# Column sums from one product, weights in chunks, and another order of transfers around the first attention step

**Profiler page.** The page is one execution under the profiler, slowest core; times in us unless marked ns, Lnnn a source line. Parts: engine busy times, 40 slices in busy tenths (PEclk is TensorE's granted clock), DMA queues, the critical chain, the costliest instruction groups (busy, mean ns, idle before and its releaser), DMA issues. The chain is left out here.

```text
span 1807.3 us, 35135 instructions
## 1 busy us (share of the span) xinstructions
PE 1651.0 (91%) x11986; PEld 1587.1 (88%) x11986; DVE 1246.5 (69%) x3748; ACT 937.3 (52%) x1912; POOL 678.2 (38%) x664
## 2 busy tenths in 40 slices
PE   7999799999999999999999999999998628888885
PEld 6999689999999999999999999999998628777874
DVE  5678356777777777777777777777777746665663
ACT  1345345555555555555555655555554515554553
POOL 0345112133322233333232333323233225887787
PEclk9999899999999999999999999999999859998997
DMA  5965321242222322222222222222214235776775
GB/s 221 330 203 182 91 53 41 57 141 73 68 59 55 78 75 63 69 69 60 53 78 75 63 69 69 64 52 75 76 55 111 78 105 106 123 125 111 115 125 70
DMA packets 199830, 170.98 MB, mean 95 GB/s; under 512 B 88414, under 2 KB 186952, under 8 KB 198984
## 3 DMA queue, kind: packets, MB, share of 16 engines
q1 hardware_dynamic: 162104, 126.12, 25.7%
q0 software_dynamic: 28512, 33.33, 10.7%
q10 hardware_dynamic: 9040, 9.29, 1.7%
HBM read 92.32 MB, written 70.52 MB: 90 GB/s over the span
## 5 line engine op out<-in xcount | busy, mean ns | idle before, releaser
L1755 POOL DMA_INDIRECT out<-m_ys,m_pl x152 | 239.1, 1573 | 86.3 <-issue 43.3
L1013 ACT ACTIVATE qk<-fr 128x384 f32<-128x384 f32 x276 | 135.1, 492 | 140.8 <-PE fr L805 140.7
L1178 POOL DMA_INDIRECT m_pay<-pz,idx x138 | 136.8, 992 | 141.4 <-issue 137.9
L1157 POOL TENSOR_TENSOR rstd<-ve,mhalf 128x3 f32<-128x3 f32 x46 | 41.3, 898 | 390.1 <-DVE ve L115 390.1
L497 PE MATMUL acc<-wk,xb 128*128 128x194 f32 x784 | 144.4, 339 | 6.0 <-DMA xb<-in_xw 3.7
L857 PE MATMUL bk<-wo,o_hi 96*128 96x384 f32 x483 | 142.8, 359 | 0.0
L844 PEld LDWEIGHTS bk<-bd,v 128*96 128x96 f32 x1104 | 130.3, 166 | 11.3 <-DVE bd L1261 6.3
L1474 DVE SCALAR_TENSOR_TENSOR logit<-lg,pos 32x256 f32<-32x256 f32 x276 | 115.8, 420 | 35.0 <-DMA pos<-rel_d 20.5
L844 PE MATMUL bk<-bd,v 128*96 128x128 f32 x1104 | 134.3, 276 | 6.0 <-DVE bd L1261 6.0
L899 PE MATMUL bk<-lin,hT 128*128 128x192 f32 x828 | 138.4, 326 | 0.8 <-ACT hT L1017 0.8
L497 PEld LDWEIGHTS acc<-wk,xb 128*128 128x128 f32 x784 | 132.1, 195 | 7.1 <-DMA xb<-in_xw 4.1
(11 more groups left out here) (312 smaller groups left out, 4911.8 us busy)
## 6 DMA issues: line engine op xcount, KB each, us to landing
xb<-in_xw SPq DMA_DIRECT2D x49, 512.0 KB, 4.1
m_pl<-m_pay SPq DMA_DIRECT2D x152, 130.0 KB, 2.5
rel_d<-relp SPq DMA_DIRECT2D x69, 252.0 KB
qk<-qk SPq DMA_DIRECT2D x276, 48.0 KB, 1.9
pos<-rel_d SPq DMA_DIRECT2D x69, 128.0 KB, 4.9
h<-hs SPq DMA_DIRECT2D x23, 288.0 KB, 3.9
hres<-hs SPq DMA_DIRECT2D x23, 288.0 KB, 3.2
out<-hres SPq DMA_DIRECT2D x23, 288.0 KB, 3.0
```

What stands on the lines that cost most here:

```text
L1013: act.activation(out, inp, func, **kw).then_inc(front_free, 1)
L1178: pool.indirect_dma_start(pay[:, :], bass.IndirectOffsetOnAxis(ap=idx[:, t, slot:slot + 1], axis=0), pz[:, u, t, :], None).then_inc(scat, 16)
L1755: pool.indirect_dma_start(out[:, :], bass.IndirectOffsetOnAxis(ap=pl[:, n % PL, IDX:IDX + 1].bitcast(U32), axis=0), ys[:, n % YS, :], None ...
```

**Timings so far.**

| | before |
|---|---|
| median of the timed runs | 1806.36 us |
| profiled execution, its time and span | 1809.23 us, span 1807.3 us |
| TensorE matmul busy | 1651.0 us, 91% |
| VectorE busy | 1246.5 us, 69% |
| ScalarE busy | 937.3 us, 52% |
| granted TensorE clock, whole span | 0.96 |
| TensorE busy and granted clock, 20 to 30 us | 6.96 of 10 us, 0.80 |
| TensorE busy, 60 to 110 us and 110 to 160 us | 46.55 and 47.97 of 50 us |
| TensorE busy and granted clock, 200 to 220 us | 9.33 of 20 us, 0.76 |
| TensorE busy and granted clock, 220 to 240 us | 14.65 of 20 us, 0.64 |

**Task.**

```python
def reference(x, txt, ...):
    t = patches(concat([x] + [shift(x, s) for s in four_shifts]))      # (32, 196, 3840)
    tn = (t - mean(t)) * rsqrt(var(t) + 1e-5) * ln_gamma + ln_beta
    h = einsum('bnp,pd->bnd', tn, W) + b                               # d = 192
    h = concat([h, txt], axis=1)                                       # 273 tokens
    a = layernorm(h)
    q, k, v = [einsum('tbf,hfa->bhta', a, w) for w in (w_q, w_k, w_v)] # 8 heads of 96
    logits = einsum('bhqa,bhka->bhqk', q, k) / 96 ** 0.5 + relative_positions(q, rel_emb)
    o = einsum('bhta,haf->tbf', einsum('bhqk,bhka->bhqa', softmax(logits), v), w_o)
    y = layernorm(a + o)
    h = h + layernorm(y + (relu(y @ lin1.T + b1) @ lin2.T + b2))
    return h + experts(layernorm(h))          # gate, 2 of 8 experts, and a shared one
```

**Modification.** The beta product gets two columns instead of one, and so yields the sums for gamma and for beta; two products with a selecting matrix spread them over the partitions, and a third adds the bias. Each fold has its own signal, and the first tile waits fold by fold. The q, k, v and feed-forward weights are loaded in eight chunks of 384 columns, at tiles 6, 10, ... 34, each with its own wait; the splits move from tiles 21, 24, ... to 11, 15, ..., and the small pieces of work of the first step move by some tiles. The last patch store goes between the moves of the first step, the ten constants go behind the read-back, and their splits into step 1.

```diff
-        loads = [(raw_a[:, 0:QKV], "wqkv_a"), (raw_b[:, 0:QKV], "wqkv_b"), (raw_a[:, QKV:], "lin1_a"),
-                 (raw_b[:, QKV:], "lin1_b2"), (raw_o[:, :, :], "wo"), (raw_q[:, :, :], "wq_t"), (raw_r[:, :, :], "rel")] + att.loads
+        loads = [(raw_q[:, :, :], "wq_t"), (raw_r[:, :, :], "rel"), (raw_o[:, :, :], "wo")] + att.loads
-        LOAD, SPLIT, PACE, REL, WO, ROWS_IN = 8, 21, 3, 26, 45, 30
+        LOAD, SPLIT, PACE, REL, ROWS_IN, WO = 6, 11, 4, 31, 30, 42
+        landed = lambda k: (w_in[k % 5], 16 + 32 * (k // 5 + 1))
 ...
         # SyncE, patch tiles
-                for dst, name in loads[n - LOAD:n - LOAD + 1] if n >= LOAD else []:
+                k, rest = divmod(n - LOAD, PACE)
+                if rest == 0 and 0 <= k < len(chunks):
+                    _, _, _, c, raw = chunks[k]
+                    done, value = landed(k)
+                    sp.wait_ge(done, value - 32)
+                    for dst, name in zip((raw_a, raw_b), parts[k]):
+                        sp.dma_start(dst[:, raw], T[name][:, c]).then_inc(done, 16)
+                for dst, name in loads[2 * k:2 * k + 2] if rest == 2 and k >= 0 else []:
 ...
-            for n in range(NT - AHEAD, NT):
+            for n in range(NT - AHEAD, NT - 1):
                 store(sp, n, n % NB)
+            end.last_store = lambda: store(sp, NT - 1, (NT - 1) % NB)
 ...
         # ScalarE
-            act.activation(c0row[:, 0, :], pc[0:1, 0, 0:D], ACT.Copy).then_inc(beta_sb, 1)
+            act.activation(sums[:, :], pc[0:2, 0, 0:D], ACT.Copy).then_inc(beta_sb, 1)
 ...
             def split(k):
-                if k == 0:
-                    act.wait_ge(att_in, 16 * (len(loads) + 2))
+                act.wait_ge(*landed(k))
 ...
         # VectorE
             for k in range(KC):
-                ins = dve.scalar_tensor_tensor(wk[:, k, 0:D], pc[:, 1, 0:D], cntn[:, :], wk[:, k, 0:D], ALU.mult,
-                                               ALU.add)
-            ins.then_inc(fold_done, 1)
-            dve.wait_ge(beta_sb, 1)
-            dve.tensor_tensor(c0row[:, 0, :], c0row[:, 0, :], c0row[:, 1, :], ALU.add).then_inc(beta_sb, 1)
+                dve.scalar_tensor_tensor(wk[:, k, 0:D], pc[:, 1, 0:D], cntn[:, :], wk[:, k, 0:D], ALU.mult,
+                                         ALU.add).then_inc(fold_done, 1)
 ...
         # TensorE
-                    m = pe.matmul(pc[0:1, 0, 0:D], shifts[:, s, k, D + 1:D + 2], shifts[:, s, k, 0:D],
+                    m = pe.matmul(pc[0:2, 0, 0:D], shifts[:, s, k, D:D + 2], shifts[:, s, k, 0:D],
                                   start=(s + k == 0), stop=(s + 1 == 5 and k == KC - 1))
             m.then_inc(beta_done, 1)
             pe.wait_ge(wk_done, 1)
-            for k in range(KC):
-                m = pe.matmul(pc[:, 1, 0:D], ones[:, :], wk[:, k, 0:D], start=(k == 0), stop=(k == KC - 1))
-            m.then_inc(c1_done, 1)
-            pe.wait_ge(beta_sb, 2)
-            pe.matmul(pc[:, 0, 0:D], ones[0:1, :], c0row[:, 0, :], start=True, stop=True).then_inc(c0_done, 1)
-            pe.wait_ge(fold_done, 1)
+            pe.wait_ge(cnt_in, 32)
+            pe.wait_ge(beta_sb, 1)
+            pe.matmul(pc[:, 1, 0:D], select[:, 0, :], sums[:, :], start=True, stop=True).then_inc(c1_done, 1)
+            pe.matmul(pc[:, 0, 0:D], select[:, 1, :], sums[:, :], start=True, stop=False)
+            pe.matmul(pc[:, 0, 0:D], ones[0:1, :], tok_b[:, :], start=False, stop=True).then_inc(c0_done, 1)
 ...
                 for k in range(KC):
+                    if n == 0:
+                        pe.wait_ge(fold_done, k + 1)
                     m = pe.matmul(acc[:, u, 0:D + 2], xb[:, u, k, :], wk[:, k, :], start=(k == 0), stop=(k == KC - 1))
 ...
         # attention, SyncE
-                if i == 0:
-                    constants()
 ...
                     for k in range(UNITS):
                         which, hd, shared, row = unit(k)
+                        if i == 0 and k == 6:
+                            embed.last_store()
                         wait_alone(sp, front_free, i * FRONT + 3 + k, passed)
                         sp.dma_start(qk[row:row + 32, which, shared, :], qk[DQ:128, which, hd, :]).then_inc(last_in, 16)
 ...
                         sp.dma_start(pos[:, t, :, :], skew).then_inc(pos_in[t], 16)
+                if i == 0:
+                    constants()
 ...
         # attention, ScalarE: behind the relp evictions
+                if i == 1:
+                    act.wait_ge(c_in, 16 * (len(rt.loads) + 5))
+                    for w, k in ((rt.ws_hi, 0), (rt.ws_low, 1), (rt.ws_tail, 2)):
+                        act.activation(w[:, :], raw_s[k], ACT.Copy)
+                    act.activation(rt.tri[:, :], raw_tri, ACT.Copy).then_inc(hi_done, 1)
 ...
         # attention, ScalarE: at the end of a step
-                if i == 0:
-                    act.wait_ge(c_in, 16 * (len(rt.loads) + 5))
-                    ...
 ...
         # attention, VectorE: split_shared() from the end of step 0 to step 1, ahead of ln1
+                if i == 1:
+                    split_shared()
 ...
-                if i == 0:
-                    split_shared()
```

More of the change, by code:

```diff
@@ L209, in embed_phase @@
         zero = sb("zero", [128, D])
-        c0row = sb("c0row", [1, 2, D])
+        tok_b, sums, select = sb("tok_b", [1, D]), sb("sums", [2, D]), sb("select", [2, 2, 128])
         c0 = sb("c0", [128, D])
@@ L241, in embed_phase @@
                    for c in range(0, DFF, 384)]
-        loads = [(raw_a[:, 0:QKV], "wqkv_a"), (raw_b[:, 0:QKV], "wqkv_b"), (raw_a[:, QKV:], "lin1_a"),
-                 (raw_b[:, QKV:], "lin1_b2"), (raw_o[:, :, :], "wo"), (raw_q[:, :, :], "wq_t"), (raw_r[:, :, :], "rel")] + att.loads
+        loads = [(raw_q[:, :, :], "wq_t"), (raw_r[:, :, :], "rel"), (raw_o[:, :, :], "wo")] + att.loads
+        parts = [("wqkv_a", "wqkv_b") if c < QKV else ("lin1_a", "lin1_b2") for c in range(0, QKV + DFF, 384)]
         SQ_COL = D + 2
-        LOAD, SPLIT, PACE, REL, WO, ROWS_IN = 8, 21, 3, 26, 45, 30
+        LOAD, SPLIT, PACE, REL, ROWS_IN, WO = 6, 11, 4, 31, 30, 42
         end.psteps, end.splits, end.att_hi, end.rel_hi = psteps, 1 + 2 * len(chunks), att_hi, rel_hi
@@ L268, in _ @@
             sp.dma_start(cnt[:, :], T["count_w"]).then_inc(cnt_in, 16)
-            sp.dma_start(c0row[:, 1, :], T["tok_b"]).then_inc(cnt_in, 16)
+            sp.dma_start(tok_b[:, :], T["tok_b"]).then_inc(cnt_in, 16)
             for k in range(5):
@@ L312, in split, with early @@
             def split(k):
-                if k == 0:
-                    act.wait_ge(att_in, 16 * (len(loads) + 2))
-                if k == 1:
+                hi, lo, low, c, raw = chunks[k]
+                act.wait_ge(*landed(k))
+                act.activation(hi[:, c], raw_a[:, raw], ACT.Copy)
+                act.activation(low[:, c], raw_b[:, raw], ACT.Copy).then_inc(att_hi, 1)
+            def early(n):
+                if n == REL + 1:
                     act.wait_ge(rel_done, 1)
@@ L319, in split @@
                     act.activation(att.r_low[:, :], pr[1], ACT.Copy).then_inc(rel_hi, 1)
[L320 to L323, removed]
+                if n == WO:
                     act.activation(att.wo[:, :, 0:D], raw_o[:, :, :], ACT.Copy).then_inc(att_hi, 1)
-            def early(n):
-                if n == ROWS_IN + 5:
+                if n == ROWS_IN + 7:
                     act.wait_ge(head.nm_done, 1)
@@ L333, in early @@
                     ins.then_inc(head.rows, 1)
-                if n == ROWS_IN + 8:
+                if n == ROWS_IN + 10:
                     for k in range(2):
@@ L366, in early @@
             def early(n):
-                if n == ROWS_IN + 3:
+                if n == ROWS_IN + 4:
                     pool.wait_ge(head.var, 1)
@@ L377, in _ @@
             dve.memset(s_tail[64:128, :].bitcast(F32), 0.0)
+            dve.memset(ones[:, :], 1.0)
+            for k in range(2):
+                dve.memset(select[:, k, :], float(k))
             dve.memset(zero[:, :], 0.0).then_inc(x_zero, 1)
-            dve.memset(ones[:, :], 1.0)
+            dve.wait_ge(x_zero, 1)
+            for k in range(2):
+                dve.memset(select[0:1, k, :], 1.0 - k)
             dve.memset(wk[:, :, D + 1], 0.0)
@@ L448, in early @@
             def early(n):
-                if n == REL:
+                if n == REL + 5:
                     dve.wait_ge(rel_hi, 1)
@@ L453, in early @@
                                       ALU.subtract).then_inc(rel_hi, 1)
-                if n == ROWS_IN + 2:
+                if n == ROWS_IN + 3:
                     dve.wait_ge(head.h_in, 16)
@@ L457, in early @@
                                 head.mv, head.ve)
-                if n == ROWS_IN + 4:
+                if n == ROWS_IN + 5:
                     dve.wait_ge(head.rstd_done, 1)
@@ L461, in early @@
                                              ALU.mult).then_inc(head.nm_done, 1)
-                if n == ROWS_IN + 9:
```

(17 more changed lines are left out.)

**Effect.** New time over old: 0.986, so faster.

The changed kernel takes 1780.72 us (median of four runs, 1779.32 to 1784.50) against 1806.23 us (four runs of the kernel before): 25.5 us less, ratio 0.986, 95% interval 0.9846 to 0.9875. The profiled execution took 1780.96 us, with a span of 1779.2 us; its span is 28.1 us shorter than that of the profiled execution before.

A forecast was written before the change was run, and what follows sets the result against it. It took chains of waits at the start and the hand-over to attention as the bound, TensorE nearly always busy between. 5.4 + 2.4 + 2 + 11.4 = 21.2 us saved gave 1785 us, 1778 to 1793 in 8 of 10 cases.

The forecast's parts named there:

- the spread of the weights: Between start and attention: weights over tiles 6 to 34, splits over 11 to 39 remove part of TensorE's x waits; 2 us.
- ScalarE's copies: Before step 1's evictions: ScalarE's copying of constants, for which TensorE waits, moves into step 1; 1.6 us saved.
- The first tile would start at 22.0 us, 5.4 us earlier: Kernel start: sums from the beta product and fold-by-fold waiting bring the first tile's product from 27.42 to about 22.0 us.
- The clock would stay up, 2.4 us more: First two tiles: with only short gaps left the clock stays up, so they take 5.8 us instead of 8.20.
- The write of the relative products would start 9.8 us earlier, and the 12.3 us to the scores stay: Hand-over to attention: SyncE issues moves and writes as data come; write 9.8 us earlier, 12.3 us from write to scores unchanged.
- The copies cost nothing in step 1: Attention step 1: ScalarE waits for TensorE there anyway, so the moved constant copies add no time.
- The way to a slower kernel, late chunks that stall ScalarE for 33 us,: Chunked weight loads land late, stalling ScalarE's squares and stores: eight chunks at about 4.1 us, 33 us, time 1818 us.

**Why the forecast of 1785 us was near the mark, and which of its terms were not.**

**The main cause of the 25.5 us is the order of SyncE's queue and of ScalarE's work in the first attention step.** With that order alone, put into the kernel before, the time fell from 1804.93 to 1793.99 us (10.9 us, 7.6 to 14.4 by the interval), and the stretch from the first attention product to step 1's first head output `o_hi` from 58.63 to 44.26 us, which is the changed kernel's 44.30 us. The column sums and the spread of the weights give the rest. In the traces, at that `o_hi`, the three parts alone or undone are worth 13.3, 8.2 and 5.6 us, together 27.0 of the 27.7 us that the changed kernel is ahead there.

The forecast was a sum of four terms, 21.2 us and 1785 us, with a range of 1778 to 1793 us. The measured 1780.72 us lies in the range, but two of its parts were much too small, the spread of the weights (by 4.3 us) and ScalarE's copies (by 2.8 us). By the traces the sum was 6.9 us short (28.1 us gained), by the medians 4.3 us; that it stayed inside owes more to the width of the range than to these two terms.

- *The first tile would start at 22.0 us, 5.4 us earlier.* It started at 23.02 us, 4.4 us earlier. The beta product, which now gives both sums, ended later: ScalarE copied it at 21.39 instead of 20.68 us. In the six traces with the new sums that copy began between 21.1 and 22.1 us, in two without them between 20.6 and 20.7 us. The difference lies in a slow first stretch of the product: its weight loads follow each other every 0.32 us until 8.9 us in the two, and until 9.6 to 11.6 us in the six, and every 0.16 us from then on, with one column or two. The granted clock reads 1.00 in that stretch, and what makes it longer is not shown.
- *The clock would stay up, 2.4 us more.* Two tiles took 5.51 instead of 8.20 us, 2.7 us less, and the granted clock from 20 to 30 us was 1.00 instead of 0.80. Before, TensorE had waited 3.0 us for the bias sum ahead of its first tile; now its gap there is 0.5 us.
- *Spreading the weights' loads and splits would save 2 us.* This is the step that failed most: 6.3 us in the two traces, and 5.9 us when the old loads and splits were put back into the changed kernel (1785.55 us). Over all traces, tile 2 to the first attention product took 147.45 to 150.23 us with the old loads and splits, and 141.06 to 142.78 us with the new. The forecast took the listed waits for x, 3.7 us, and halved them. It left out that a tile behind waits for x can run in part at half speed (4.58 instead of 2.88 us), and that TensorE also waited for VectorE near the splits. Of the 6.3 us, 3.2 are shorter stalls at the loads (6.0 us lost before, 2.8 after), 3.1 the gaps around the waits for VectorE (3.2 us of waits listed before, 0.9 after). With the splits at the old pace of three tiles, these gaps grew by 0.8 us, so the pace is a part of that; where the other 2.3 us come from was not tried.
- *The write of the relative products would start 9.8 us earlier, and the 12.3 us to the scores stay.* Right: 9.95 us less from the first attention product to the first logits, and 12.26 us from write to logits. With the last store alone put back ahead of the twelve moves, 3.6 us of it returned, which leaves 6.4 us to the constants. These are eleven and not ten, and SyncE issued them in 5.95 us.
- *Moving ScalarE's copies would save their 1.6 us.* The mechanism was right and the size was not: 4.4 us less from the first logits to `o_hi`. With the copies and VectorE's splits of the same constants put back, the changed kernel took 1784.30 us, and that stretch 23.20 instead of 19.00 us. The copies make TensorE wait 1.81 instead of 0.81 us, and some seventeen products behind the longer wait take 0.52 us, not 0.33. The term priced the wait and not the speed behind it. The granted clock from 200 to 240 us was 0.94 in the changed kernel and 0.70 before. It is a mean of the two levels: behind the wait, from 231 to 237 us, it was 0.50 before (1.2 GHz), and in the changed kernel 1.00 (2.4 GHz) from 207 to 214 us. The Trainium skill, "TensorE: Matmul & The Clock Gate", section "What's actually happening", says that the array's low rate is its rest state and that activity lifts it. The trace agrees: products of one shape take 0.52 us behind the long wait and 0.33 us after a run of work.
- *The copies cost nothing in step 1.* Right: they run there at 223.96 us, while ScalarE waits for TensorE, and ScalarE's next eviction begins 7.66 us after the one ahead of them (223.47 to 231.13 us), exactly as long as in the kernel that has them back in step 0. The time from `o_hi` to the end, 1563.6 us against 1564.0, is too uncertain to show it: over eight traces it lies between 1559.0 and 1564.0 us.
- *The way to a slower kernel, late chunks that stall ScalarE for 33 us,* did not come about: a chunk landed within 4.2 to 6.2 us (medians), and was read five tiles after its issue.

What stays open: with the column sums alone the timed gain was 3.5 us (0.7 to 5.2 by the interval) though its trace is 8.2 us ahead at `o_hi`. The timed parts add to 19.2 us (3.5, 10.9 and 4.8; the last is 6.1 when each kernel is compared with the kernel before timed beside it), less than the 25.5 us; with executions of one kernel several us apart, how the first part and its overlap with the others share the difference is not settled.

**What to carry to other kernels.**

At a hand-over between stages, read the queue of the issuing engine in order: small transfers that nobody waits for yet cost their issue time when they stand ahead of those on which the next stage waits (here eleven constants, 5.95 us of issue and 6.4 us of delay), and a transfer whose data is not ready holds back ready ones behind it (here one store, 0.33 us of issue and 3.6 us of delay). Price a wait of TensorE by the products behind it too: 1.6 us of copies cost 4.2 us. Where a loop is nearly bound by one engine, spread side loads and side work over its whole length, and count all its waits, not only those for the loads.

**What was not expected of the hardware.**

A wait for x of 1.87 us was followed by a tile of 4.58 us, and in another kernel one of 1.85 us by a tile of 2.90 us: of two gaps of nearly the same length one left TensorE at half speed and the other did not. In the first attention step, by contrast, the length of the gap sorted all eight traces. There TensorE ran fifteen products, waited for ScalarE and ran on: behind gaps of 0.25 to 0.89 us (five kernels) products took 0.33 to 0.35 us from the second on, behind gaps of 1.81 to 2.78 us (three kernels) some seventeen took 0.52 us. The speed ahead of the gap made no difference: with 0.52 us up to the gap they were at 0.34 us behind 0.25 us of waiting, and with 0.34 us up to the gap they were at 0.52 us behind 2.78 us. So 1.6 us of copies became 4.2 us.
